# Masking the edge tiles of a sliding-window attention: a VectorE product on P in place of mask matmuls on the scores

**Trace summary.** How to read it: one execution, slowest core, us unless ns; L and a number is a source line. 1 busy time by engine, 2 the same in 40 slices (tenths; PEclk the granted TensorE clock), 3 DMA queues, 4 the chain that set the end, 5 groups by cost and what they waited for, 6 DMA issues and landing times.

```text
span 1186.3 us, 14429 instructions; the slowest of 8 cores (1175.0 to 1186.3 us)
## 1 busy us (share of the span) xinstructions
PE 939.9 (79%) x4834; PEld 380.2 (32%) x4834; DVE 610.8 (51%) x736; ACT 625.6 (53%) x486; POOL 158.2 (13%) x213
## 2 busy tenths in 40 slices
PE   0977898663655787798966999999599999999991
PEld 0523333221212232232322333333233344344440
DVE  0027767564667766677779332244733325732225
ACT  0385888765564777755644777556357740021000
POOL 1100000000012222222120060000005100006004
PEclk9998999877757999998988999999899999999996
DMA  9995553696035566775442113331111333224201
GB/s 156 186 159 162 152 169 111 189 299 217 1 106 160 165 195 178 217 202 183 131 156 94 44 54 125 124 90 36 36 27 54 124 117 107 72 62 144 71 27 71
DMA packets 48934, 147.40 MB, mean 124 GB/s; under 512 B 6624, under 2 KB 6624, under 8 KB 46816
## 3 DMA queue, kind: packets, MB, share of 16 engines
q1 hardware_dynamic: 34128, 85.66, 24.1%
q0 software_dynamic: 14736, 60.83, 19.4%
HBM read 141.22 MB, written 18.87 MB: 135 GB/s over the span
## 4 chain that ended last, share of the span: by engine, by line
PE 50%; DVE 21%; DMA 15%; issue 6%; ACT 4%; POOL 2%; DVEq 1%; SPq 0%; POOLq 0%; ACTq 0%
PE gps L460 15%; PE gps L474 12%; PE gps L432 4%; PE pvO L539 4%; PE gps L420 4%; PE spsP L515 4%; DMA wq_h<-wqP 4%; DMA qin<-w1P 4%; PE pvD L545 3%; DVE qout L680 3%; DMA qld<-w1P 3%; DMA qld<-w2P 3%; DVE qx L677 2%; ACT Tst L591 2%; DVE den_sb L637 2%
## 5 line engine op out<-in xcount | busy, mean ns | idle before, releaser
L591 ACT ACTIVATE Tst<-spsP 128x1024 f32<-128x1024 f32 x288 | 283.6, 1022 | 236.1 <-PE spsP L515 144.1
L616 ACT ACTIVATE Pst<-Tst,cm 128x3072 bf16<-128x3072 f32 x96 | 273.9, 2854 | 12.7 <-ACT Tst L591 1.7
L460 PE MATMUL gps<-QT,ring 128*128 128x512 bf16 x1024 | 238.0, 387 | 40.2 <-DVE QT L711 32.6
L474 PE MATMUL gps<-hT,ring 128*128 128x512 bf16 x1024 | 234.2, 384 | 15.7 <-DMA ring<-w2q 9.5
L460 PEld LDWEIGHTS gps<-QT,ring 128*128 128x128 fp8e4 x1024 | 97.2, 99 | 170.2 <-issue 66.7
L515 PE MATMUL spsP<-QT,KT 64*128 64x512 bf16 x576 | 106.1, 399 | 53.3 <-ACT Tst L591 52.5
L539 PE MATMUL pvO<-Pst,Vv 128*64 128x512 bf16 x576 | 119.0, 407 | 32.4 <-ACT Pst L616 17.9
L474 PEld LDWEIGHTS gps<-hT,ring 128*128 128x128 fp8e4 x1024 | 97.9, 99 | 144.5 <-issue 35.9
L752 DVE TENSOR_SCALAR hT<-gps,b_sb 128x512 bf16<-128x512 f32 x62 | 46.3, 747 | 140.7 <-PE gps L460 140.7
L545 PE MATMUL pvD<-Pst,vrep 128*64 128x512 bf16 x576 | 117.1, 399 | 0.0
L577 ACT ACTIVATE hT<-gps,b_sb 128x512 bf16<-128x512 f32 x66 | 45.0, 682 | 118.8 <-PE gps L460 118.8
(11 more groups left out here) (79 smaller groups left out, 679.6 us busy)
## 6 DMA issues: line engine op xcount, KB each, us to landing
qin<-w1P SPq DMA_DIRECT2D x32, 512.0 KB, 5.1
qin<-w2P SPq DMA_DIRECT2D x32, 512.0 KB, 5.3
qld<-w1P POOLq DMA_DIRECT2D x32, 512.0 KB, 4.5
ring<-w1q SPq DMA_DIRECT2D x64, 256.0 KB, 2.7
qld<-w2P POOLq DMA_DIRECT2D x32, 512.0 KB, 4.4
ring<-w2q SPq DMA_DIRECT2D x64, 256.0 KB, 2.8
ring<-wob SPq DMA_DIRECT2D x32, 256.0 KB, 3.0
xb<-xP POOLq DMA_DIRECT2D x6, 1024.0 KB, 22.2
```

Of the source, the lines that this page charges most:

```text
L460: mm = tensor.matmul(out[:, :], weight(tile, (fc % 2) * 8 + dc), QT_r[:, k, dc, :], start=(dc == 0), stop=(dc == DCH - 1))
L474: mm = tensor.matmul(out[:, :], weight(tile, fc % 16), hT[:, fc * 512:(fc + 1) * 512], start=(fc == 0), stop=(fc == NFC - 1))
L591: scalar.activation(Tst[:, (T % 3) * 1024:(T % 3 + 1) * 1024], spsP[T % 2][:, :], AF.Tanh, scale=1.0 / 240.0).then_inc(sem["tanh"], 1)
L616: scalar.activation(Pst[c % 2][:, :], Tst[:, :], AF.Exp, bias=cm30[:, :], scale=30.0).then_inc(sem["expd"], 1)
```

**Timings so far.**

| what | before |
|---|---|
| time, median of 3 runs | 1191.37 us (1185.59 to 1199.85) |
| the profiled execution's own time | 1187.87 us |
| span of its slowest core | 1186.3 us |
| spans of the eight cores | 1175.0 to 1186.3 us |
| TensorE (PE) matmul busy | 939.9 us, 79% |
| VectorE (DVE) busy | 610.8 us, 51% |
| ScalarE (ACT) busy | 625.6 us, 53% |
| GpSimd (POOL) busy | 158.2 us, 13% |
| mean granted TensorE clock, cores | 0.918 to 0.923 |
| chain that ended last, by engine | PE 50%, DVE 21%, DMA 15%, issue 6%, ACT 4% |

**Reference program.**

```python
# x: (4, 4096, 1024); 16 query heads, 4 key/value heads, head size 64
q, k, v = x @ Wq.T, x @ Wk.T, x @ Wv.T          # split into heads; k, v repeated 4 times
scores = einsum('bhqd,bhkd->bhqk', q, k) / 8
scores = 30 * tanh(scores / 30)
mask = (j <= i) & (j > i - 1024)
p = softmax(where(mask, scores, -1e30))
x = layernorm(x + einsum('bhqk,bkhd->bqhd', p, v) @ Wo.T)
# weights quantized to -1, 0, 1: round(W / (mean|W| + 1e-5)), clipped
h = relu(x @ Wq1.T + b1)                         # 1024 -> 4096
x = layernorm(x + h @ Wq2.T + b2)                # 4096 -> 1024
```

**Patch.** Before, the two edge tiles of a unit got a second pair of matmuls, identity times a table of 0 and -1e30, accumulated onto the scores. Now the scores are not masked; after the exp, VectorE multiplies the edge tile of P in place by a table of 0 and 1. The product stands in VectorE's slot between the evacuation of the first two groups and the normalization. TensorE takes the first chunk of a unit in the order 1, 2, 0, and waits for the mask ahead of the first and of the last tile. The identity and its load are gone.

```diff
             def scores(T):
...
                         QT_r[base:base + 64, blk, p * 4:(p + 1) * 4, q0:q0 + 128],
-                        start=True, stop=not edge)
-                if edge:
-                    moff = 0 if t == 0 else 512
-                    for par in range(2):
-                        mm = tensor.matmul(out[:, par * 512:(par + 1) * 512], id_sb[:, :],
-                                           tri_sb[:, moff:moff + 512], start=False, stop=True)
+                        start=True, stop=True)
                 mm.then_inc(sem["score"], 1)
 
             def pv(c):
...
-                for i in range(3):
+                order = (1, 2, 0) if third == 0 else (0, 1, 2)
+                for i in order:
                     t = third * 3 + i
+                    if t == 0:
+                        tensor.wait_ge(sem["mask"], 2 * u + 1)
+                    elif t == NREL - 1:
+                        tensor.wait_ge(sem["mask"], 2 * u + 2)
...
-                            start=(t == 0), stop=(t == NREL - 1), tile_position=(0, par * 64))
+                            start=(t == 1), stop=(t == NREL - 1), tile_position=(0, par * 64))
...
+            def mask(c):
+                vector.wait_ge(sem["expd"], c + 1)
+                i, off = (0, 0) if c % 3 == 0 else (2, 512)
+                P = Pst[c % 2][:, i * 1024:(i + 1) * 1024].rearrange("p (r q) -> p r q", r=2)
+                tri = tri_sb[:, off:off + 512].unsqueeze(1).to_broadcast([128, 2, 512])
+                vector.tensor_tensor(P, P, tri, ALU.mult).then_inc(sem["mask"], 1)
...
                 for pos, it in enumerate(FILL[c][:2]):
                     if GROUP[it][1] == "v":
                         evacuate(it)
+                if c % 3 != 1 and c < NCHUNK:
+                    mask(c)
                 if c % 3 == 2 and c < NCHUNK:
                     normalize(c // 3)
...
-    m0 = np.where(u <= qi, NEG, 0.0).astype(np.float32)
-    m8 = np.where(u > qi, NEG, 0.0).astype(np.float32)
+    m0 = np.where(u <= qi, 0.0, 1.0).astype(np.float32)
+    m8 = np.where(u > qi, 0.0, 1.0).astype(np.float32)
```

More of the change, by code:

```diff
@@ L14 @@
 AX = mybir.AxisListType
-NEG = -1.0e30
 B, S, DM = 4, 4096, 1024
@@ L161 @@
         "qld0", "qld1", "q2cmp", "qout0", "qout1",
[1 row of a table removed]
+        "score", "tanh", "expd", "mask", "pv", "normd", "g", "ga", "gd",
         "w0", "w1", "w2", "w3", "w4", "w5", "xl0", "xl1",
@@ L179, in build_nc @@
     trimask = nc.dram_tensor("trimask", [128, 1024], BF16, kind="ExternalInput").ap()
-    identin = nc.dram_tensor("identin", [128, 128], BF16, kind="ExternalInput").ap()
     validrep = nc.dram_tensor("validrep", [128, CTXCH * 64], BF16, kind="ExternalInput").ap()
@@ L193, in build_nc @@
         tri_sb = sb("tri_sb", [128, 1024], BF16)
-        id_sb = sb("id_sb", [128, 128], BF16)
         b1_sb = sb("b1_sb", [128, NFC], F32)
@@ L276, in p_sync @@
             sync.dma_start(tri_sb[:, :], trimask).then_inc(sem["lds"], 16)
-            sync.dma_start(id_sb[:, :], identin).then_inc(sem["lds"], 16)
             sync.dma_start(b1_sb[:, :], b1c).then_inc(sem["lds"], 16)
@@ L503, in scores @@
                 ca = qt + t
-                edge = t in (0, NREL - 1)
                 if t == 0 and u == 1:
@@ L548, in pv @@
                             P[:, i * 1024 + par * 512: i * 1024 + par * 512 + 512],
-                            start=(t == 0), stop=(t == NREL - 1), tile_position=(0, par * 64))
+                            start=(t == 1), stop=(t == NREL - 1), tile_position=(0, par * 64))
                 mm.then_inc(sem["pv"], 1)
             tensor.wait_ge(sem["consts"], 1)
-            tensor.wait_ge(sem["lds"], 16 * 5)
+            tensor.wait_ge(sem["lds"], 16 * 4)
             for it in PROLOGUE:
@@ L594, in p_scalar @@
             scalar.wait_ge(sem["consts"], 1)
-            scalar.wait_ge(sem["lds"], 16 * 5)
+            scalar.wait_ge(sem["lds"], 16 * 4)
             for kind, cb, j in PROLOGUE:
@@ L797, in p_vector @@
             vector.memset(cm30[:, :], -30.0).then_inc(sem["consts"], 1)
-            vector.wait_ge(sem["lds"], 16 * 5)
+            vector.wait_ge(sem["lds"], 16 * 4)
             for c in range(NSLOT):
@@ L872, in _host_inputs @@
                        axis=1)).astype(ml_dtypes.bfloat16)
-    ident = np.eye(128, dtype=ml_dtypes.bfloat16)
     shared = dict(wqP=wqP, wkP=wkP, wvP=wvP, woP=woP, w1P=w1P, w2P=w2P,
-                  b1c=b1c, b2c=b2c, trimask=trim, identin=ident)
+                  b1c=b1c, b2c=b2c, trimask=trim)
     in_maps = []
```

**After the run.** Change in run time: +6.3%.

The changed kernel took 1263.82 us (median of 4, 1262.07 to 1264.38) against 1189.57 us (1185.59 to 1199.85) of the kernel before, a ratio of 1.0631 with a 95% interval of 1.0599 to 1.0662: 6.3% slower. First the page of the kernel after: its span, TensorE's busy line and the shares of the chain by engine.

The account below looks back on a forecast made before the run. No single engine was taken to bound the whole kernel: TensorE paces 700 to 800 us, but waits for VectorE from 400 to 500. 16 us lost and 8 gained gave 1191 + 8 = 1199 us, range 1182 to 1222.

Parts of the forecast that it names:

- The mask matmuls are worth 14 us where TensorE is full: Some 50 slots with TensorE full, two in three with an edge tile: dropping each mask matmul pair saves 0.43 us.
- A product costs VectorE about 0.75 us: Each of 64 added VectorE products of 128x1024 was estimated at 0.75 us, 48 us in all, 90 at the slower rate.
- the way to a gain: Strongest opposing case: masks fit VectorE's waits for weight loads, the 14 us are kept, 1177 us; faster by over 1%: 0.15.
- The quantization stage loses 16 us: In the quantization stage, the last tile's mask lengthens VectorE's own chain by 1.3 to 2 us in each of ten units.
- the priced link: Quantization stage, last tile: mask 0.75 us, handoffs and last matmuls 0.5 to 1.2, together 1.3 to 2 us per unit.
- The first tile's mask, which the forecast named without a price: Quantization stage: it stands behind two quantizations, where TensorE already waited 2.19 us for the normalization.
- TensorE will wait for some of them, so I count 8: Where TensorE is full, products queue behind VectorE's evacuation and side work, so 8 us of the 14 us is gained.
- a discount of 6 us on 14 us of gain: Where TensorE is full, its waits for some products reduce the counted gain from 14 us to 8.

**Why the prediction was wrong.**

A small loss was forecast, 1199 us with a range to 1222; 1264 came. Below, "units" are counted 0 to 31, and how far a stretch of them fell behind is taken from the starts of the normalizations on the slowest core before and after.

- **The mask matmuls are worth 14 us where TensorE is full: right in size.** With no mask at all the kernel took 1176.3 us, 1.3% or 16 us under the kernel before.
- **A product costs VectorE about 0.75 us: right** (0.72), and as work it is nearly free. With all 64 products in place, but on a scratch tile and TensorE not waiting for them, the kernel took 1177.2 us. That this is also the 1177 us which the forecast named as the way to a gain is chance: no kernel that masks by the product came near it, the best took 1213.1.
- **The quantization stage loses 16 us: the priced link is right, the sum is short.** The forecast gave the last tile's mask 1.3 to 2 us in VectorE's chain; from the start of that mask (442.24 us) to the start of the normalization (443.80) it took 1.56. But between the starts of the first and the last quantization lay 336.8 us where there had been 313.3, 23.5 more. With the product on the last tile alone it was 11.5 more, with it on the first alone 21.5. The first tile's mask, which the forecast named without a price, cost more than the priced one, so that 16 is not further off is in part luck.
- **"TensorE will wait for some of them, so I count 8": the step that failed.** Outside the quantization stage the waits were priced as a discount of 6 us on 14 us of gain. The kernel did not gain 8 us there: it fell 27.9 us behind in units 0 to 9, ahead of the quantizations, and 18.2 us in units 20 to 31, behind them.

The main cause of the 74 us is TensorE's wait for the masks, 143.8 us in 56 of 64 tiles, part of it in place of waits that were there before (TensorE's idle time grew by 75 us). With that wait taken away, and the products left in VectorE's order on a scratch tile, the time went from 1263.8 to 1177.2 us. The wait is long because the product stands late in VectorE's fixed order. In a projection unit VectorE ran the last tile's mask, the wait for P V, the normalization, two sums, two evacuations and the next mask, 9.8 us, while TensorE had needed 7.1 us for the slot. The forecast never added up that route. Putting the first tile's product right behind the normalization, and the last tile's one evacuation earlier, cut the loss of units 0 to 10 from 31.2 to 3.0 us, with the same 64 products.

A second cost follows from the first. After a wait of 1.90 us in the projection stage the granted clock fell from 1.00 to 0.50, 2.4 to 1.2 GHz, and was back at 1.00 after some 7 us. The Trainium skill, "TensorE: Matmul & The Clock Gate", section "HAM oscillation — how this bites in real kernels", tells of matmul bursts that each start at the low clock because of a wait before them. The trace agrees, with 0.50 after the wait; here the wait is for VectorE, not for a transfer as in its example. Over the kernel the clock was 0.886 on the median core where it had been 0.92, and the same 4626 recorded matmuls took 941.1 us where the kernel without masks and waits took 899.4. A projection unit grew by about 4.9 us (21.5 to 26.3, from the starts of the normalizations), though its two waits add up to 0.56 + 1.90 = 2.5 us. The forecast had no term for this, though the trace before held a case: after a wait of 2.61 us for exp the clock was 0.59 from 219 to 222 us, where it had been 1.00. How much of the 42 us lay on the path was not measured by itself.

In the quantization stage the order is not the whole story. With both products put ahead of the quantizations the waits for the mask almost vanished there (0.3 us from 355 to 640 us), but units 10 to 17 still fell 12.1 us behind (17.5 with the last tile's behind the quantizations); VectorE then waited 13.8 us for exp from 355 to 640 us. That the dependence there costs time at either place is shown; through which of the late evacuations, quantizations and scores it does so stays open.

**What to carry to other kernels.**

Before work moves to an idler engine, walk that engine's fixed order from the last result it hands over to the next one it must hand over, and add it up: if it is longer than the slot of the engine that waits, the wait comes in every round, however low the busy share. A product of 0.7 us was cheap as work and dear as a link between two queues; to price such a link, run the same work without the wait. If the link has to be there, put the work directly behind the step after which its input is ready, ahead of all side work, and allow for a wait of TensorE that costs more than its length, for the clock.

**What the hardware showed that was not expected.**

- A wait of about 2 us between matmuls can be followed by half the clock: 1.00 up to 152 us, 0.50 from 154 to 158, 1.00 from 160 (projection stage, slowest core, a wait of 1.90 us). A fill of matmuls that began at 0.50 took 5.07 us for 15 recorded, and one at 1.00 took 3.61 us for 16. The length of the wait did not decide it: in the kernel before, a wait of 2.19 us in the quantization stage (462.16 us) had 1.00 before and behind it. What did is not shown.
- The mask table is 512 wide and repeated twice within the operand, and the product still ran at the rate of two plain bf16 operands: median 0.68 us for 1024 elements, where 512 took 0.425. With f32 among the operands 512 took 0.692. The Trainium skill, "VectorE: DVE Perf Modes", section "What auto-detection actually checks", says that a product of two tensors goes at its faster rate if every tensor is of 16 bits with a step of one. The trace agrees, a repeated operand included.
